# Mixture of eight experts after two attention layers: gates multiplied into the tokens instead of into the expert outputs

### Which function is being tuned?

```python
def _L1_ffn_ref(x, router_w, router_b, expert_w, expert_b):
    B, N, D, C, E, K = (8, 8192, 128, 128, 8, 2)
    router_probs = jax.nn.softmax(x @ router_w + router_b, axis=-1)
    top_p, top_i = jax.lax.top_k(router_probs, K)
    top_p = top_p / jnp.sum(top_p, axis=-1, keepdims=True)
    expert_out = jnp.einsum('bnd,edc->bnec', x, expert_w) + expert_b
    gathered = jnp.take_along_axis(expert_out, top_i[..., None], axis=2)
    return jnp.einsum('bnk,bnkc->bnc', top_p, gathered)
...
    t = _to_tokens(x)
    t = t + _L1_attn_ref(_ln_t(t), ...)
    t = t + _L1_ffn_ref(_ln_t(t), L1_ffn_router_w, L1_ffn_router_b, L1_ffn_expert_w, L1_ffn_expert_b)
```

### Which lines change?

Both operands of the mixture swap places. For each expert x the gate of every token is spread over all 128 partitions by a TensorE multiplication with a constant f16 selector (`spread_gate`; the gate is split into a high and a low f16 part, 32 rows apart, so that f32 precision is kept), VectorE multiplies the spread gate into the normalised tokens (`scale_tokens`), and TensorE multiplies these scaled tokens by the expert's weights, the eight products and the bias accumulating in one PSUM bank. The accumulation in SBUF and its transposes are gone. The two best are found by replacing them in the list (`match_replace`) and subtracting, without indices. Normalisation moves to GpSimd, with three buffers of normalised tokens. The loops over the turns are unrolled. Removed lines stand in the listing above and are left out here.

```diff
 def experts(nc, ctx, t, out):
     def sem(name):
         return ctx.enter_context(nc.semaphore("moe_" + name))
     def sb(name, shape, dt=F32):
         return ctx.enter_context(nc.sbuf_tensor("moe_" + name, shape, dt))
     ln = TokenNorm(nc, ctx, t, "ln2")
...
+    r_ready, r_taken, shifted, exped = sem("r_ready"), sem("r_taken"), sem("shifted"), sem("exped")
+    gated, gt_ready, gt_taken, high, split = sem("gated"), sem("gt_ready"), sem("gt_taken"), sem("high"), sem("split")
+    wide_ready, scaled, multiplied = sem("wide_ready"), sem("scaled"), sem("multiplied")
+    y_ready, summed = sem("y_ready"), sem("summed")
     stored = [sem(f"stored_{j}") for j in range(2)]
...
+    own_sem, made, pick_own = sem("own"), sem("made"), sem("pick_own")
+    LOW = 32
+    ROWS = LOW + EXPERTS
+    G_SCALE = 4096.0
+    PLACES = 4
     lg = sb("lg", [128, QT, EXPERTS])
+    rest = sb("rest", [128, QT, EXPERTS])
     mx, den = sb("mx", [128, QT]), sb("den", [128, QT])
     best = sb("best", [128, QT, 8])
...
+    gates = sb("gates", [128, QT, ROWS])
+    gt = sb("gt", [EXPERTS, 2, CH])
+    parts = sb("gate_parts", [128, 2, CH], F16)
+    pick = sb("pick", [128, EXPERTS, C], F16)
+    pick_one = sb("pick_one", [ROWS, EXPERTS])
+    gx = sb("gated_x", [128, PLACES, CH])
+    xh3 = sb("xh", [128, 3, CH])
     y = sb("y", [128, 2, CH])
     gate_scratch = sb("gate", [128, 1])
...
+    rbk, gtb, yb = t["M"][:, 1, :], t["O"][:, 0, :], t["O"][:, 1, :]
+    wide_banks = t["S"][:, :, :].rearrange("p a (b n) -> p (a b) n", b=2)
     img = out.rearrange("b c n -> c b n")
     block = ctx.enter_context(nc.Block())
+    TURNS = range(GROUPS + 2)
     @block.tensor
     def _(pe):
...
+        def spread_gate(m, x):
+            n = m * EXPERTS + x
+            if n >= PLACES:
+                pe.wait_ge(scaled, n - PLACES + 1)
+            pe.matmul(wide_banks[:, x % PLACES, :], pick[:, x, :], parts[:, m % 2, :], start=True, stop=True) \
+              .then_inc(wide_ready, 1)
+        ln.pe_mean(pe, 0)
+        for g in TURNS:
+            f, m = g - 1, g - 2
             if live(f):
                 pe.wait_ge(ln.normed, f + 1)
                 pe.wait_ge(r_taken, f)
                 for k in range(QT):
...
+                    last = pe.matmul(rbk[:, k * EXPERTS:(k + 1) * EXPERTS], xh3[:, f % 3, k * 128:(k + 1) * 128],
                                      t["rw"][:, :], start=True, stop=True)
                 last.then_inc(r_ready, 1)
...
+            if live(m):
+                pe.wait_ge(summed, m)
+                pe.wait_ge(gt_taken, m + 1)
+                pe.matmul(yb, t["eb"][:, :], gt[:, m % 2, :], start=True, stop=False)
+                for x in range(EXPERTS):
+                    n = m * EXPERTS + x
+                    pe.wait_ge(scaled, n + 1)
+                    last = pe.matmul(yb, t["ew"][:, x, :], gx[:, n % PLACES, :], start=False, stop=(x == EXPERTS - 1))
+                    last.then_inc(multiplied, 1)
+                    if x + PLACES < EXPERTS:
+                        spread_gate(m, x + PLACES)
+                    if x == 0 and live(g):
+                        ln.pe_var(pe, g)
+                    if x == 4 and live(f):
+                        pe.wait_ge(gated, f + 1)
+                        for k in range(QT):
+                            last = pe.matmul(gtb[0:ROWS, k * 128:(k + 1) * 128], gates[:, k, :], t["ident"][:, :],
+                                             start=True, stop=True)
+                        last.then_inc(gt_ready, 1)
+                    if x == 5 and live(g + 1):
+                        ln.pe_mean(pe, g + 1)
+            else:
+                if live(g):
+                    ln.pe_var(pe, g)
+                if live(f):
+                    pe.wait_ge(gated, f + 1)
+                    for k in range(QT):
+                        last = pe.matmul(gtb[0:ROWS, k * 128:(k + 1) * 128], gates[:, k, :], t["ident"][:, :],
+                                         start=True, stop=True)
+                    last.then_inc(gt_ready, 1)
+                if live(g + 1):
+                    ln.pe_mean(pe, g + 1)
             if live(f):
...
+                pe.wait_ge(split, f + 1)
+                if f == 0:
+                    pe.wait_ge(made, 3)
+                for x in range(PLACES):
+                    spread_gate(f, x)
     @block.scalar
     def _(act):
         load_exp_and_ln(nc, act)
...
+        for g in TURNS:
+            f, m = g - 1, g - 2
             if live(g):
...
+                ln.act_square(act, g, g % 2)
             if live(f):
...
+                act.wait_ge(shifted, f + 1)
                 act.activation(lg[:, :, :], lg[:, :, :], ACT.Exp).then_inc(exped, 1)
             if live(g):
                 ln.act_rstd(act, g)
...
+            if live(f):
+                if f == 0:
+                    act.wait_ge(made, 2)
+                act.wait_ge(gt_ready, f + 1)
+                if f > 1:
+                    act.wait_ge(wide_ready, (f - 1) * EXPERTS)
+                    act.wait_ge(multiplied, (f - 1) * EXPERTS)
+                act.activation(parts[0:ROWS, f % 2, :], gtb[0:ROWS, :], ACT.Identity, scale=G_SCALE).then_inc(high, 1)
+                act.activation(gt[:, f % 2, :], gtb[0:EXPERTS, :], ACT.Identity).then_inc(gt_taken, 1)
     @block.vector
     def _(dve):
         own = Steps(dve, own_sem)
...
         def wide(v):
             return v.rearrange("p (t o) -> p t o", o=1).broadcast_to([128, QT, EXPERTS])
...
+        picks = Steps(dve, pick_own)
+        dve.memset(parts[:, :, :], 0.0).then_inc(made, 1)
+        picks.inc(dve.memset(gates[:, :, :], 0.0))
+        picks.inc(dve.memset(best[:, :, :], 0.0))
+        picks.inc(dve.memset(pick[:, :, :], 0.0))
+        picks.inc(dve.tensor_tensor(pick_one[:, :], t["ident"][0:ROWS, 0:EXPERTS], t["ident"][0:ROWS, LOW:LOW + EXPERTS],
+                                    ALU.add))
+        picks.sync()
+        dve.tensor_scalar(pick[0:ROWS, :, :], pick_one[:, :].rearrange("p (e o) -> p e o", o=1)
+                          .broadcast_to([ROWS, EXPERTS, C]), 1.0 / G_SCALE, None, ALU.mult).then_inc(made, 1)
+        def scale_tokens(m, x):
+            n = m * EXPERTS + x
+            dve.wait_ge(wide_ready, n + 1)
+            if n >= PLACES:
+                dve.wait_ge(multiplied, n - PLACES + 1)
+            dve.tensor_tensor(gx[:, n % PLACES, :], xh3[:, m % 3, :], wide_banks[:, x % PLACES, :], ALU.mult) \
+               .then_inc(scaled, 1)
+        def shifted_logits(f):
+            dve.wait_ge(r_ready, f + 1)
+            dve.tensor_tensor(lg[:, :, :], rbk[:, 0:QT * EXPERTS].rearrange("p (t e) -> p t e", t=QT),
+                              t["rb"][:, :, :], ALU.add).then_inc(r_taken, 1)
+            dve.wait_ge(r_taken, f + 1)
+            own.inc(dve.tensor_reduce(mx[:, :], lg[:, :, :], AX.X, ALU.max))
+            own.sync()
+            dve.tensor_tensor(lg[:, :, :], lg[:, :, :], wide(mx[:, :]), ALU.subtract).then_inc(shifted, 1)
+        def two_best(f):
+            dve.wait_ge(exped, f + 1)
+            for k in range(QT):
+                last = dve.max(best[:, k, :], lg[:, k, :])
+            own.inc(last)
+            own.sync_apart(gate_scratch[:, 0:1])
+            own.inc(dve.tensor_tensor(den[:, :], best[:, :, 0], best[:, :, 1], ALU.add))
+            own.inc(dve.memset(best[:, :, 2:8], -1.0))
+            own.sync_apart(gate_scratch[:, 0:1])
+            for k in range(QT):
+                last = dve.match_replace(rest[:, k, :], best[:, k, :], lg[:, k, :], 0.0)
+            own.inc(last)
+            own.inc(dve.reciprocal(den[:, :], den[:, :]))
+            own.sync_apart(gate_scratch[:, 0:1])
+            own.inc(dve.tensor_tensor(rest[:, :, :], lg[:, :, :], rest[:, :, :], ALU.subtract))
+            own.sync()
+            dve.wait_ge(gt_ready, f)
+            own.inc(dve.tensor_tensor(gates[:, :, 0:EXPERTS], rest[:, :, :], wide(den[:, :]), ALU.mult))
+            dve.tensor_tensor(gates[:, :, LOW:ROWS], rest[:, :, :], wide(den[:, :]), ALU.mult).then_inc(gated, 1)
+        def low_parts(f):
+            low = slice(LOW, ROWS)
+            dve.wait_ge(high, f + 1)
+            dve.wait_ge(gt_taken, f + 1)
+            dve.scalar_tensor_tensor(parts[low, f % 2, :], gtb[low, :], G_SCALE, parts[low, f % 2, :],
+                                     ALU.mult, ALU.subtract).then_inc(split, 1)
+        for g in TURNS:
+            f, m = g - 1, g - 2
+            if g == 0:
+                ln.dve_center(dve, 0, 0)
+            if live(m):
+                scale_tokens(m, 0)
+                scale_tokens(m, 1)
             if live(f):
...
+                shifted_logits(f)
+            if live(m):
+                scale_tokens(m, 2)
             if live(f):
...
+                two_best(f)
+            if live(m):
+                for x in range(3, 6):
+                    scale_tokens(m, x)
             if live(f):
...
+                low_parts(f)
+            if live(m):
```

(81 more changed lines are left out.)

### What does the profiler show before the change?

The page is one execution under the profiler, slowest core; times in us unless marked ns, Lnnn a source line. Parts: engine busy times, 40 slices in busy tenths (PEclk is TensorE's granted clock), DMA queues, the critical chain, the costliest instruction groups (busy, mean ns, idle before and its releaser), DMA issues. The chain is left out here.

```text
span 5365.0 us, 142310 instructions
## 1 busy us (share of the span) xinstructions
PE 4655.8 (87%) x59202; PEld 2097.1 (39%) x59202; DVE 4326.8 (81%) x8823; ACT 2486.6 (46%) x2723; POOL 1899.3 (35%) x2252
## 2 busy tenths in 40 slices
PE   0007999999999999999999999999999959998888
PEld 0001444444433333333444444444444426663343
DVE  9997778777788888888777787777778448878998
ACT  0000555555555555555555555555555635541111
POOL 3206666666611111113666666666660000000000
PEclk9996999999999999999999999999999978888999
DMA  9902000000022222221000000000000020000000
GB/s 386 424 6 54 12 16 19 18 20 21 16 80 84 85 84 85 86 86 49 21 16 16 16 17 20 15 16 11 9 13 9 10 80 0 0 1 12 18 16 18
DMA packets 162643, 263.21 MB, mean 49 GB/s; under 512 B 85576, under 2 KB 111952, under 8 KB 148816
## 3 DMA queue, kind: packets, MB, share of 16 engines
q1 hardware_dynamic: 77744, 119.52, 6.7%
q0 software_dynamic: 73872, 68.61, 5.1%
q10 hardware_dynamic: 10512, 67.44, 3.0%
HBM read 144.82 MB, written 85.26 MB: 43 GB/s over the span
## 5 line engine op out<-in xcount | busy, mean ns | idle before, releaser
L373 DVE TENSOR_REDUCE mx<-M 128x1 f32<-128x512 f32 x4096 | 2701.4, 687 | 627.3 <-PE M L86 598.7
L244 ACT ACTIVATE probs<-S 128x1024 f32<-128x1024 f32 x2048 | 2098.1, 1024 | 1659.0 <-PE S L86 1642.1
L86 PE MATMUL M<-k_stack,q_stack 96*32 96x512 f16 x16384 | 1754.6, 387 | 52.9 <-DVE mx L373 32.1
L86 PE MATMUL S<-q_stack,k_stack 97*32 97x512 f16 x16384 | 1313.0, 379 | 8.1 <-PEq L1660 6.9
L1004 POOL DMA_INDIRECT gval<-in_edge_values,gidx x1024 | 970.8, 948 | 342.9 <-issue 342.9
L304 PE MATMUL O<-probs,v 128*32 128x512 f32 x8192 | 1091.4, 593 | 0.6 <-ACT o_sums L232 0.3
L315 PE MATMUL O<-probs,ones 128*32 128x512 f32 x8192 | 1091.4, 592 | 0.0
L86 PEld LDWEIGHTS M<-k_stack,q_stack 96*32 96x32 f16 x16384 | 514.6, 94 | 1005.5 <-DVE mx L373 548.5
L86 PEld LDWEIGHTS S<-q_stack,k_stack 97*32 97x32 f16 x16384 | 520.0, 97 | 811.7 <-issue 571.1
L838 POOL DMA_INDIRECT slot_table<-ev,idx x640 | 623.9, 975 | 240.3 <-issue 240.3
L634 PE MATMUL M<-mv,gmat 128*128 128x8 f32 x2 | 0.6, 356 | 406.8 <-DVE mv L611 406.8
(11 more groups left out here) (181 smaller groups left out, 3288.2 us busy)
## 6 DMA issues: line engine op xcount, KB each, us to landing
slot_table<-edge_zero ACTq DMA_DIRECT2D x64, 1024.0 KB, 20.2
edge_rc<-in_edges SPq DMA_DIRECT2D x32, 1024.0 KB, 9.9
list<-slot_table POOLq DMA_DIRECT2D x128, 256.0 KB, 3.3
slots<-slot_table POOLq DMA_DIRECT2D x128, 256.0 KB, 3.3
gval<-in_edge_values,gidx POOLq DMA_INDIRECT x1024
x_norm<-in_x SPq DMA_DIRECT2D x62, 256.0 KB
k_stack<-stage SPq DMA_DIRECT2D x384, 32.0 KB
q_stack<-stage SPq DMA_DIRECT2D x384, 32.0 KB
```

Of the source, the lines that this page charges most:

```text
L86: last = pe.matmul(out[r:r + D, :], stationary[:, r:r + D], moving, **flags)
L244: act.activation(t["probs"][:, (g * self.STEPS + s) % PROBS, :], t["S"][:, s % 2, :], ACT.Exp, scale=SCALE) \
L373: dve.reduce_max(t["mx8"][:, block % 2, row, kc:kc + 1], bank, AX.X).then_inc(self.m_taken, 1)
```

### What were the times without the change?

| what | value |
|---|---|
| time, median of 3 runs | 5359.98 us (5353.59 to 5367.11) |
| profiled execution, its own time | 5366.66 us |
| its span | 5365.0 us |
| whole span, TensorE / VectorE / ScalarE / GpSimd busy | 87% / 81% / 46% / 35% |
| 5000 to 5100 us (experts), TensorE / VectorE / ScalarE / GpSimd busy | 83.5 / 90.7 / 15.3 / 0.0 us of 100 |
| granted TensorE clock in that stretch | 0.98 |

### What was expected?

The prediction took TensorE to bound the changed experts stage: 13 us of work plus 1.4 us of stalls make a 14.4 us turn, 1.7 us less over thirty turns saves 51 us, giving 5310 us, range 5276 to 5346.

### Faster or slower?

The kernel now needs 0.95% less time.

The changed kernel takes 5303.95 us (median of 4 runs, 5297.39 to 5316.73), against 5356.78 us of the kernel before on the same chip: 0.9905 of it, 95% interval 0.9876 to 0.9934 (the ratios of this document are not the quotients of two medians, and differ from them a little). The profiled execution took 5316.73 us, with a span of 5315.1 us.

The account below looks back on a forecast made before the run.

Parts of the forecast that it names:

- The bound moves from VectorE to TensorE: Experts stage, each turn: VectorE's work falls to 10.5 us, TensorE's becomes 13 us, so TensorE sets the new turn.
- The forecast's sum for VectorE: VectorE's work in a new turn: products 5.4 us, centring and output sum 1.4, low part 0.7, logits 0.6, gates 2.4.
- VectorE alone sets the old turn: Old experts turn of 16.1 us: set by VectorE's 32 accumulations, about 8.5 us, and gate arithmetic of 4.2 us before them.
- 13 us of work and 1.4 us of stalls, 14.4 in all: New experts turn: TensorE's 11.3 us plus 1.7 for spreads make 13 us; stalls of 1.4 us bring it to 14.4.
- The price of a spread: TensorE's eight f16 spreads a turn: estimated at half a 0.43 us pass each, 1.7 us in all.
- the way to a slower kernel: Spreads cost a whole pass (1.7 us more), four-bank handshakes stall TensorE 1.2 us: turn 17.3 us, about 5396 us; slower: chance 0.08.
- Where the stalls lie: TensorE waits for VectorE's gates before the fourth expert, and for gate transposes, ScalarE copies and low part before the seventh; 1.4 us.
- Set-up and ends cancel out: Stage's ends: setup memsets (3 us) and last turn against second turn leave the 51 us saved over thirty turns nearly unchanged.
- GpSimd's normalisation is off the path: Normalisation, moved from VectorE to GpSimd in the experts stage, was claimed to be off the path; no size given.
- The forecast's 16.1 us a turn: Old experts turn: first and last recorded centring lie 482.7 us and 30 turns apart, so 16.1 us each.

### Why was the prediction right?

**The cause.** The kernel got 53 us faster (0.9905 of before, 0.9876 to 0.9934) because the steady turn of the experts stage fell from 16.10 to 14.56 us, 29 times; a second turn that has no products yet gave 7 us more. It fell because two things came together, of which neither does it alone: VectorE's gates became shorter, and VectorE no longer waits for a loop through TensorE (from the last accumulation, over the transposes of the accumulator, to the residual), which the swap of the operands removes. With the two-best gates by replacement alone, in the old kernel, VectorE's gates took 1.8 us instead of 4.2, and the time stayed (ratio 0.9996, 0.9979 to 1.0014): VectorE then waited 2.32 us in an ordinary turn for TensorE's accumulator transposes. With the swapped operands but the old gates, and GpSimd kept out of VectorE's way, the turn was 15.76 us, as an ordinary one before. With both it is 14.56. Of the 1.54 us a turn, 1.04 lie between the unrolled turns of the two kernels (15.60 and 14.56); its other ordinary turns, nearly all of them looped, were longer than that and make up 0.22, and its five long turns 0.28. No run unrolled the loops alone. The swap is one way to take that wait out, and not the only one: the old layout with the cheap gates and the residual added after the accumulations came to 0.9927 of the old time (0.9904 to 0.9949), with 14.8 us for a looped turn and 14.66 for an unrolled one, only 0.1 more than the changed kernel. What the swap adds beyond that is room: VectorE is busy for 61 us of 100, and one stall of TensorE is left to take out.

**The bound moves from VectorE to TensorE: right.** In 100 us of the stage VectorE went from 90.7 us busy to 61.2, TensorE from 83.5 to 94.8. With the low part moved behind the last scalings, TensorE was busy for 100 us of 100. The forecast's sum for VectorE, 10.5 us a turn, was too high: 61.2 us of 100 are 8.9 us of a turn, and its gates took 1.9 us where 2.4 had been estimated. That changed nothing, since VectorE had time to spare.

**VectorE alone sets the old turn: not the whole of it.** The prediction called the old turn VectorE's work. It is, but TensorE's loop from the last accumulation to the residual ended within 0.1 us of the gates (5137.37 against 5137.44 us in one turn), and with the gates cut by 2.4 us the turn stayed as it was. The forecast did not need that step, since it computed the new turn from its own parts; anyone who had subtracted the saved VectorE time from the old turn in the old layout would have forecast some 70 us (2.3 us in 30 turns) that don't come.

**13 us of work and 1.4 us of stalls, 14.4 in all: right in the sum, both terms off.** The turn is 14.56. Without the stall it is 13.54, so the work was 0.5 us more than forecast and the stall, 1.02, was 0.4 less. An f32 product of 512 columns is two passes of 0.43 us. The price of a spread, half such a pass (0.22 us; product and spread together take 1.08), was right; it had been an estimate, and one whole pass was the way to a slower kernel. The Trainium skill's page "TensorE: Matmul & The Clock Gate", section "Wait — 56ns, not 53.3ns?", gives 215.7 ns between multiplications of 512 columns at 2.4 GHz. The trace agrees: three spreads in a row loaded their weights 0.22 us apart at a granted clock of 1.00. The half microsecond that the forecast's work lacked lies in the small pieces: at the paces forecast, the 22 f32 passes of 512 columns and the eight spreads make 11.2 of the 13.54 us, so that 2.4 are left for the router's eight passes, the eight gate transposes and the changes from one kind of product to the next, where the forecast's sum had 1.8. Which of them is worth how much was not tested.

**Where the stalls lie: half right.** Two were forecast, before the fourth and before the seventh product. Only the second exists. The gates end early enough for the fourth (by about 1.1 us; with the old gates, 2.3 us longer, and GpSimd kept out of their way, the turn grew by 1.2 us and TensorE waited 0.94 us there). The seventh product waits behind two ScalarE copies and the low part: moving that one VectorE instruction two places back took 32 us off the kernel.

**Set-up and ends cancel out: a little off.** The set-up of the constants, 3 us in the forecast, took 2 and cost nothing: VectorE does it from 4832.68 to 4834.67 us, while it would wait for the first mean, which TensorE ends at 4834.59. The second turn gave 7.3 us and the end took 2.05, so the steady turns gave 44.7 us and not 51.

**GpSimd's normalisation is off the path: right, by luck of the order.** The forecast gave no reason for it. The product takes 1.26 us, nearly twice VectorE's 0.68, and does no harm where it runs now: it starts 0.33 us before the end of a scaling, and VectorE then has nothing to do for 4.43 us. Beside the old gates the same instruction cost 1.1 us a turn, enough to make the swap slower than the old kernel (1.0058, 1.0041 to 1.0075).

**Not in the forecast: five long turns.** The old kernel had five turns of 17.4 to 17.6 us among those of 15.6 to 15.9, some 8 us in all (87.3 us for the five, less 5 x 15.82). They are told below. The forecast's 16.1 us a turn, a mean over all turns, has them in it, so their going is part of the gain that it counted without naming.

### What carries over to other kernels?

When one engine is nearly full, look for the second chain that ends just before its wait would start; time saved on the full engine turns into a wait for that chain, and two changes that are each worth next to nothing can be worth 50 us together. Try the cheapest way to take that wait out first: here, once the gates were cheap, moving one sum gave most of the gain. After the bound has moved, read what stands ahead of the instruction that the new bottleneck waits for: an instruction that nobody needs yet (here the low part) costs its length, and the wait for its own inputs, in the other engine's time. When work goes to GpSimd, see which VectorE instructions run beside it.

### What did the runs show of the hardware?

One of VectorE's small `tensor_scalar` instructions, all in SBUF, lasted 1.38 us instead of 0.28 in nearly every turn while GpSimd multiplied two SBUF tiles (1.26 us), and at most 288 ns when GpSimd was held back behind the gates. Held back, GpSimd's product ran beside VectorE's scalings, which read one operand from PSUM, and those did not suffer. Their timeline, in that run:

```profile
5065.28 1.87 DVE L1552 TENSOR_TENSOR moe_gated_x<-moe_xh,S 128x512 f32<-128x512 f32 x3
5065.53 1.27 POOL L1641 TENSOR_TENSOR moe_xh<-ln_xc,ln_rs 128x512 f32<-128x512 f32 x1 [14.50 <-DVE moe_gates L1594]
```

The three scalings take 1.87 us, as long as the three of the changed kernel that end while GpSimd has hardly begun (1.88 us). The Trainium skill's page "SBUF — State Buffer", section "Who interferes with whom", says that VectorE contends with GpSimd in its 2-port modes, which `tensor_scalar` can enter, or, when GpSimd reads SBUF, with two SBUF inputs, and not with at most one SBUF input outside those modes. Both runs agree, by the 1.38 and the 1.87 us; in which mode the `tensor_scalar` ran, the traces don't show.

TensorE's granted clock fell for a few microseconds in a few turns of the old kernel. Windows of the kernel before, one in a turn of 17.58 us and one in an ordinary turn:

```profile
core 0: us, PE busy (x) PEld busy (x) DVE busy (x) ACT busy (x) POOL busy (x), PEclk, DMA share, GB/s
4889.70:4893.10 3.40, 3.40 (x6) 1.32 (x6) 2.18 (x22) 0.91 (x3) 0.00 (x0) 0.54 0.01 2
5132.40:5134.40 2.00, 2.00 (x6) 1.04 (x6) 1.10 (x11) 0.82 (x3) 0.00 (x0) 1.00 0.00 0
```

and the same four passes in its timeline, first in the long turn with what TensorE did before:

```profile
4888.75 1.04 PE L1452 MATMUL O<-ident,moe_gates 128*8 128x128 f32 x8 [1.18 <-DVE moe_acc L1584]
...
4889.72 3.58 PE L1463 MATMUL S<-expert_w,ln_xh 128*128 128x512 f32 x4
```

then in the ordinary one:

```profile
5131.42 1.04 PE L1452 MATMUL O<-ident,moe_gates 128*8 128x128 f32 x8 [1.10 <-DVE moe_acc L1584]
...
5132.39 1.98 PE L1463 MATMUL S<-expert_w,ln_xh 128*128 128x512 f32 x4
```

At a granted clock of 0.54, close to the lower of the two levels (1.2 GHz), the four passes took 3.58 us instead of 1.98 at the full 2.4 GHz. TensorE had waited 1.18 us for the last accumulation before; but the ordinary turn has the same wait, of 1.10 us, so the trace shows the price of the drop, 1.5 to 1.8 us a turn, and not what sets it off. Every long turn of the other kernels holds such a drop to 0.50 as well: six turns with the cheap gates alone, one of 16.44 us with the residual added after the accumulations, and three of 18.5 us in the changed kernel with the old gates, where TensorE waits 2.04 us in a turn. With GpSimd held back there, and that wait at 0.94 us, none came; but most turns with the same waits kept the full clock, so the cause stays open. The changed kernel, in whose turn the profile shows one idle stretch of TensorE, of 0.74 us, had no such turn and ran at 1.00 from 5000 to 5100 us, where the kernel before had 0.98.
